# Mixture-of-experts tail of a vision tower: second product with the expert's matrix as weights, results stored from two queues

## What was changed

The second product's operands are exchanged: the expert's 128 x 64 matrix is the weights, the hidden units are streamed, so that the result stands in PSUM with features on partitions, two tiles in each half of them, and the passes go to the two halves in turn. VectorE transposes 32 x 32 blocks on the way out, where it copied. A round's result is stored in four DMAs of 32 partitions with pieces of 128 bytes, two from SyncE and two from GpSimd, where it was one DMA of GpSimd with pieces of 256 bytes. SyncE loads eight rounds' tokens ahead of the loop and then, in each round, sends its two stores and loads tokens eight rounds ahead. ScalarE's queue fetches the weights of the second 16 further tiles before ScalarE enters the loop; none are fetched in the loop.

```diff
+        def result_parts(g, k, h):
+            p = (2 * k + h) * 32
+            dst = slots_y[g * 512:(g + 1) * 512, h * 32:(h + 1) * 32].rearrange("(k q t) n -> k t q n", k=2, q=8)[k]
+            return dst, yg[p:p + 32, g % 4, :].rearrange("t (q n) -> t q n", q=8)
+
+        def experts_of(engine, n):
+            return nc.values_load_multi_w_load_instructions(texp[0:1, n:n + 16], engines=(engine,), min_val=0,
+                                                            max_val=EXPERTS - 1)[1]
+
+        def further(queue, n, expert):
+            r, e = slice((n % 2) * 64, (n % 2 + 1) * 64), bass.ds(expert, 1)
+            queue.dma_start(w12[:, n, :], w_two[e, :, :].rearrange("e p n -> (e p) n")).then_inc(wd_in[n // 4], 16)
+            queue.dma_start(w1_all[EXPERTS // 2 + n // 2][r, :], w_one[e, :, :].rearrange("e p n -> (e p) n")).then_inc(wd_in[n // 4], 16)
...
@@ SyncE
-            es = nc.values_load_multi_w_load_instructions(texp[0:1, 0:SLOT_TILES - EXPERTS],
...
+            es = experts_of(mybir.EngineType.SP, 0)
             for n in range(16):
-                further(n)
+                further(sp, n, es[n])
             sp.wait_ge(scattered, NMOST * 16)
             sp.wait_ge(scattered_rest, (32 - NMOST) * 16)
+            for g in range(XG):
+                tokens(g)
             for g in range(GROUPS):
-                if g >= XG:
-                    sp.wait_ge(xg_turned, g - XG + 1)
-                tokens(g)
-                if 4 <= g < 20:
-                    further(g + 12)
+                sp.wait_ge(yg_ready, g + 1)
+                for s in range(2):
+                    dst, src = result_parts(g, s, 0)
+                    sp.dma_start(dst, src).then_inc(yg_sent[g % 4], 16)
+                if g + XG < GROUPS:
+                    sp.wait_ge(xg_turned, g + 1)
+                    tokens(g + XG)
@@ GpSimd
             for g in range(GROUPS):
                 pool.wait_ge(yg_ready, g + 1)
-                pool.dma_start(slots_y[g * 512:(g + 1) * 512, :].rearrange("(k p) n -> p k n", k=4),
-                               yg[:, g % 4, :].rearrange("p (k n) -> p k n", k=4)).then_inc(yg_out[g % 4], 16)
+                for s in range(2):
+                    dst, src = result_parts(g, s, 1)
+                    pool.dma_start(dst, src).then_inc(yg_out[g % 4], 16)
             for s in range(4):
-                pool.wait_ge(yg_out[s], GROUPS // 4 * 16)
+                pool.wait_ge(yg_out[s], GROUPS // 4 * 32)
+                pool.wait_ge(yg_sent[s], GROUPS // 4 * 32)
@@ ScalarE
+            act.wait_ge(texp_ready, 1)
+            es = experts_of(mybir.EngineType.Activation, 16)
+            for n in range(16):
+                further(act, n + 16, es[n])
             act.wait_ge(first_sent, 80)
             turned(0)
             turned(1)
@@ VectorE
             def outputs(g):
                 dve.wait_ge(yg_full, g + 1)
                 if g > 3:
-                    dve.wait_ge(yg_out[g % 4], g // 4 * 16)
-                dve.tensor_copy(yg[:, g % 4, :], PC[g % 2][:, 0:256]).then_inc(yg_ready, 1)
+                    dve.wait_ge(yg_out[g % 4], g // 4 * 32)
+                    dve.wait_ge(yg_sent[g % 4], g // 4 * 32)
+                dve.transpose(yg[:, g % 4, :], PC[g % 2][:, 0:256]).then_inc(yg_ready, 1)
@@ TensorE
-                for k in range(4):
-                    last = pe.matmul(PC[g % 2][:, k * 64:(k + 1) * 64], hid[:, g % 2, k * 128:(k + 1) * 128], w2_all[4 * g + k],
+                for k in (0, 2, 1, 3):
+                    m, o = slice((k // 2) * 64, (k // 2 + 1) * 64), slice(k % 2 * 128, (k % 2 + 1) * 128)
+                    last = pe.matmul(PC[g % 2][m, o], w2_all[4 * g + k], hid[:, g % 2, k * 128:(k + 1) * 128],
                                      start=True, stop=True)
                 last.then_inc(yg_full, 1)
```

More of the change, by code:

```diff
@@ L267, in vit_tower @@
         xg_turned, xgt_ready, hid_full, hid_ready = sem("xg_turned"), sem("xgt_ready"), sem("hid_full"), sem("hid_ready")
-        odd_ready = sem("odd_ready")
+        odd_ready, yg_sent = sem("odd_ready"), [sem(f"yg_sent{s}") for s in range(4)]
         yg_full, yg_ready = sem("yg_full"), sem("yg_ready")
```

## What the kernel has to compute

```python
logits = xf @ Wr + br
topk_logits, topk_idx = jax.lax.top_k(logits, TOP_K)
gates = jax.nn.softmax(topk_logits, axis=1)
...
for e in range(E):
    h = jax.nn.relu(xf @ W1[e] + b1[e])      # 64 -> 128
    y = h @ W2[e] + b2[e]                    # 128 -> 64
    out = out + combine[:, e:e + 1] * y
```

## The kernel as it stood

| what | value |
|---|---|
| time, median of 3 | 939.17 us (938.02 to 942.38) |
| time of the profiled execution | 939.15 us |
| its span | 937.4 us |
| PE (matmul) busy | 695.2 us, 74% |
| PEld (weight load) busy | 422.7 us, 45% |
| DVE (VectorE) busy | 578.7 us, 62% |
| ACT (ScalarE) busy | 311.5 us, 33% |
| POOL (GpSimd) busy | 90.1 us, 10% |
| chain that ended last | PE 67%, DVE 16%, POOL 6%, issue 5%, DMA 2% |

### Its profile

The page is one execution under the profiler, slowest core; times in us unless marked ns, Lnnn a source line. Parts: engine busy times, 40 slices in busy tenths (PEclk is TensorE's granted clock), DMA queues, the critical chain, the costliest instruction groups (busy, mean ns, idle before and its releaser), DMA issues.

```text
span 937.4 us, 24129 instructions
## 1 busy us (share of the span) xinstructions
PE 695.2 (74%) x10916; PEld 422.7 (45%) x10916; DVE 578.7 (62%) x760; ACT 311.5 (33%) x444; POOL 90.1 (10%) x111
## 2 busy tenths in 40 slices
PE   4859995666689965765799879979887894079910
PEld 2446663111545631114465456537435683058810
DVE  1266886898478868984688679946315658014512
ACT  0103545930134559501254597002132130014300
POOL 2000000000000000000000000000010002743375
PEclk7577997689789996796899979999886787589955
DMA  8200001001300000003100000030033000236311
GB/s 299 70 25 7 11 8 68 1 1 68 123 17 3 1 2 1 2 23 116 69 2 2 2 2 3 3 136 8 23 73 155 1 2 6 58 91 168 87 24 43
DMA packets 38656, 42.21 MB, mean 45 GB/s; under 512 B 26733, under 2 KB 32666, under 8 KB 37786
## 3 DMA queue, kind: packets, MB, share of 16 engines
q1 hardware_dynamic: 35066, 32.28, 11.0%
q0 software_dynamic: 3488, 8.39, 3.1%
HBM read 32.26 MB, written 8.39 MB: 43 GB/s over the span
## 4 chain that ended last, share of the span: by engine, by line
PE 67%; DVE 16%; POOL 6%; issue 5%; DMA 2%; ACT 1%; SPq 1%; POOLq 0%; DVEq 0%; ACTq 0%
PE banks L1261 12%; PE banks L1154 7%; PE banks L1242 7%; PE banks L1169 7%; DVE pool L654 5%; PE banks L1251 4%; PE banks L1230 4%; POOL slots_x L469 3%; PE banks L1138 3%; POOL big L484 3%; PE banks L1407 3%; PE banks L1523 3%; DVE pool L643 3%; PE banks L1326 2%; PE banks L1195 2%
## 5 line engine op out<-in xcount | busy, mean ns | idle before, releaser
L513 ACT ACTIVATE big<-banks,cur 128x512 f32<-128x512 f32 x192 | 121.6, 684 | 172.1 <-PE banks L1261 172.1
L710 DVE BATCH_NORM_STATS2 pool<-big 128x6 f32<-128x512 f32 x192 | 120.7, 678 | 61.7 <-ACT big L513 61.5
L1261 PEld LDWEIGHTS banks<-tyx,pool 64*128 64x128 f32 x1536 | 97.2, 194 | 84.8 <-issue 78.0
L643 DVE STREAM_TRANSPOSE pool<-big 128x1024 f32<-128x1024 f32 x96 | 111.8, 1221 | 15.4 <-PE banks L1154 7.7
L1261 PE MATMUL banks<-tyx,pool 64*128 64x128 f32 x1536 | 116.1, 293 | 4.0 <-DVE pool L704 4.0
L1154 PE MATMUL banks<-pool,fyw 32*32 32x512 f32 x1536 | 70.7, 760 | 57.7 <-DVE pool L654 43.3
L499 ACT ACTIVATE big<-big,bn 128x1024 f32<-128x1024 f32 x96 | 109.0, 1226 | 2.2 <-DVEq L742 2.2
L704 DVE STREAM_TRANSPOSE pool<-banks 128x2048 f32<-128x2048 f32 x24 | 88.7, 3711 | 4.0 <-PE banks L1230 4.0
L1407 PE MATMUL banks<-ident 128*128 128x256 bf16 x352 | 54.0, 316 | 32.8 <-DMA slots_x<-big,slot 32.1
L1169 PE MATMUL banks<-pool,fxs 64*64 64x384 f32 x384 | 67.9, 830 | 9.2 <-DVEq L658 5.1
L1242 PE MATMUL banks<-big,cur 64*64 64x512 f32 x512 | 72.2, 635 | 2.6 <-DVE pool L704 2.6
(11 more groups left out here) (234 smaller groups left out, 800.1 us busy)
## 6 DMA issues: line engine op xcount, KB each, us to landing
pool<-in_L_tok_fw SPq DMA_DIRECT2D x24, 768.0 KB, 5.5
pool<-in_w_first SPq DMA_DIRECT2D x4, 1024.0 KB, 9.1
slots_x<-big POOLq DMA_DIRECT2D x2, 1536.0 KB, 8.1
pool<-slots_x SPq DMA_DIRECT2D x24, 128.0 KB, 2.6
slots_y<-big POOLq DMA_DIRECT2D x24, 128.0 KB, 2.6
pool<-in_w_two SPq DMA_DIRECT2D x32, 32.5 KB, 2.1
pool<-in_x SPq DMA_DIRECT2D x64, 8.0 KB
pool<-in_L_ffn_W SPq DMA_DIRECT2D x32, 32.0 KB, 2.1
```

The source lines that it names most:

```text
L513: act.activation(dst, P[c % 2].rearrange("p (h n) -> p h n", h=2), ACT.Identity, bias=cur[:, 128:129]).then_inc(free, 1)
L643: dve.transpose(vt[:, (2 * j + i // 2) % 3, o:o + 1024], big[:, j, i * 1024:(i + 1) * 1024]).then_inc(vt_ready, 1)
L710: dve.bn_stats(stats[:, (2 * p + a) * NC + c, :], src).then_inc(stat_done, 1)
L1261: last = pe.matmul(o, zt[m, p % 2, c * 4 + k, :], tyx[m, :], start=False, stop=(k == 3))
```

## Expected

The prediction took TensorE to bound the experts' loop, 2.12 us a round: 24 x 0.32 = 7.7 us gained, 0.75 us back, about -7 us, 932.2 us. It predicted 932.5 us, range 929.5 to 940 us.

## Measured

Change in run time: -1.0%.

The changed kernel takes 930.6 us (median of 12 executions; the kernel before, measured beside it, 939.7 us). The ratio is 0.990, 95% interval 0.9866 to 0.9935: faster by 1.0%. The profiled execution took 935.82 us, with a span of 934.0 us.

The account below looks back on a forecast made before the run.

Parts of the forecast that it names:

- the forecast's step: Second product in the experts' loop: passes in the two column halves overlap, so eight take about 0.62 us instead of 1.03.
- The rival: Second product, a follow-up's rival: loading 64 weight columns is what is cheap, halves play no part; still 0.59 us; no chance given.
- the forecast's 0.95 us: Second product's eight passes if column halves do not overlap, from 128*64 passes ahead of the bias product, 1.9 us for 16.
- the turns: Second product: its eight passes go to the two column halves in turn, like the first product's row halves, 0.65 us for eight.
- The round: Experts' loop: 2.12 - 0.40 = 1.72 us, estimated at 1.8 because some added work shows through; 24 x 0.32 = 7.7 us gained.
- The added stores: GpSimd in the loop: two stores a round instead of one of 756 ns, 1.4 to 1.5 us, just below 1.72.
- the strongest other way: Loop: GpSimd's stores or full DMA engines fill the ring of four; round 2.3 us, end near 944 us; chance of slower 0.13.
- SyncE's balance: SyncE in the loop: loses two weight fetches of 0.4 us, gains two stores, about what it had, 1.6 to 2.0 us.
- The end of the loop: Last round, ahead of the gather: two stores are issued before the gather, 0.75 us given back.
- The sum: Whole kernel: 7.7 us gained in the loop, 0.75 us back at its end, about -7 us, 932.2 us.

## Afterwards

### Why the prediction was right, and where its account was wrong

**The outcome.** Forecast was a gain of about 7 us (932.5 us, range 929.5 to 940); measured were 930.6 us against 939.7, ratio 0.990 (0.9866 to 0.9935), and in the traces 7.2 us less between the loop's start and the gather.

**The main cause is that the passes of the second product now run two at a time, one in each column half** (64 of TensorE's 128 columns, whose results stand in 64 of PSUM's 128 partitions). Eight of them took 1.03 us and now take 0.59, in a loop whose limit is TensorE in both kernels. With the 128 x 128 weights of before they start one by one, 112 ns apart; with the exchanged operands they start in pairs, 6 to 7 ns apart, and a pair every 111 ns. So a pass did not get cheaper; two share the time of one. This was the forecast's step: passes in the two column halves overlap, as those of the first product do in two row halves, and 1.03 us becomes 0.62. The trace bears it out, and the first product's passes start in pairs as well.

The Trainium skill has this very exchange in "TensorEngine Tiling (Array Packing)", When to Use Tiling, as a swap with 2x column tiling, and says under Key Properties that different tiles can load weights and multiply in parallel. The trace agrees, by the pairs.

**The rival, that narrower weights alone make a pass cheaper,** explains only passes that stream 64 columns. With half-width weights alone, in the old operand order, in one column half and with half of the product left out, the passes start one by one, 58 ns apart, and eight took 0.61 us. The changed kernel streams 128 columns. An earlier product of the kernel before, with the same 128 x 64 weights in one column half, streams 96 and takes 83 ns a pass; from the two, a pass with 128 would take 58 + 2 x 25 = 108 ns, an estimate, and eight of them 0.86 us, not 0.59. The width of the weights would allow more: another earlier product, with 128 x 64 weights, 64 columns streamed and the halves in turn, starts two passes every 58 ns, where one half alone starts one. So two halves do work side by side, and the 111 ns of a pair is not the time to load narrow weights. No run had the exchanged operands in one column half alone, so the price without overlap was not measured; the forecast's 0.95 us was read from transposes of the same shape.

With weights of 128 columns it is the other way round: 128 streamed columns instead of 64 made eight passes take 1.09 us instead of 1.03, still 112 ns apart. The Trainium skill says of the weight load in "TensorE: Matmul & The Clock Gate", LDWEIGHTS: its time goes by the columns of the weights, not by the contraction rows. The trace agrees: a load is recorded with 191 ns for 128 rows x 128 columns, 186 for 64 x 128 and 136 for 128 x 64.

**The step that was not needed: the turns.** The forecast tied the overlap to passes that go to the two halves in turn. With all passes of one half ahead of those of the other, eight took 0.60 us and the kernel 932.31 us, ratio 0.9911 (0.9877 to 0.9946). The passes still start in pairs, now 13 to 14 ns apart. So both halves have to be used, but not in turn. The size, 0.62 us forecast against 0.59 measured, was taken over from the first product and not worked out.

**The round.** Estimated were 1.8 us, measured 1.78, where 2.12 - 0.44 would give 1.68. The difference was put down to GpSimd, SyncE or the DMA engines; it is TensorE's own. The two filler passes behind the 64-column weights take 0.32 us instead of 0.22, in the changed kernel and equally in the run with half-width weights and no other change. At the start of the loop, behind the first product with its weights of 64 rows, they take 0.33 us in both kernels; so it comes with passes that fill half of the array, by rows or by columns, ahead of passes that fill it. That is 24 x 0.10 = 2.4 us of the loop given back. TensorE was busy for 10.00 of 10 us in a stretch of the loop, so nothing else held it. "TensorEngine Tiling (Array Packing)" of the Trainium skill, Key Properties, says that a change of tiling mode drains TensorE; the 0.10 us would fit, but no run here shows that it is a drain.

**The added stores.** That two stores a round fit beside TensorE was right: 0.585 us each on GpSimd, 1.17 us a round where up to 1.5 us was estimated. So the strongest other way, GpSimd at 0.75 us a store or the DMA engines running full and 944 us, did not come: the DMA engines stood at 0.79, against 0.74 before.

**SyncE's balance**, two fetches of weights out and two stores in, was right, and matters more than the prediction made of it. With the fetches left in SyncE's loop the otherwise changed kernel took 945.44 us, ratio 1.006 (1.0024 to 1.0096) to the kernel before: five issues took 2.96 us a round, the ring of result tiles ran full, TensorE waited for tokens, and after 10 us in which it was busy for 6.90 its granted clock was 0.58 over the next 10, mostly the lower level of 1.2 GHz. Moving the fetches alone, in the kernel before, gave a ratio of 0.9977 (0.9947 to 1.0006) and no shorter loop. So the move gains nothing by itself and is what lets the rest gain.

**The end of the loop.** Estimated were 0.75 us lost ahead of the gather, measured 0.97: GpSimd sends the last five stores one after another, and the four ahead of the last take 2.29 us.

**The sum.** TensorE's rounds give 24 x 0.34 = 8.2 us, the end takes 1.0 us back, and 7.2 us remain, as the traces show. That the medians differ by 9.1 us is within the interval; a cause for the other 2 us was not found, and the two profiled executions alone were 3.8 us apart ahead of the loop, in a stage that the change does not touch.

### What to carry to other kernels

Where one operand of a product has 64 columns, make it the weights and put the results of two tiles into the two column halves: here two passes then ran in the time of one. Price the pair by a product of the kernel whose passes already run in two halves, and look in the trace at when single passes start, since the time of a whole group does not tell two passes at a time from one that takes half as long. Then check the engine that takes up the added issues: a queue whose issues take longer than the new round gives all of the gain back, so work that it does in the loop has to leave first, even where that work costs nothing in the kernel as it is.

### What the runs showed of the hardware beyond what was expected

- Passes whose results go to the two column halves start in pairs even where the program has all of one half first: 13 to 14 ns apart, against 6 to 7 ns with the halves in turn, and a pair every 111 ns in both.
- An fp32 pass at the granted clock 1.00: 112 ns with 128 x 128 weights, whether 64 or 128 columns are streamed; with 128 x 64 weights in one column half 58 ns with 64 columns streamed and 83 ns with 96.
- Two bf16 filler passes take 0.22 us behind passes with 128 x 128 weights, and 0.32 to 0.33 us behind passes with 128 x 64 or 64 x 128 weights.
- A GpSimd store of 256 pieces of 128 bytes takes 585 ns to issue, one of 512 pieces of 256 bytes 756 ns: half the pieces save less than a quarter.
